# V and X1 products of a gated-scan attention kernel placed elsewhere in the step, with other banks, waits and fillers

## The diff under test

- V goes to bank 5 for even steps and bank 4 for odd ones (bank 2 for the last), and both V products of a pair are issued in the odd step, one before and one after `gate_of_h(t, 1)`. Each waits for the tile before the previous one to be copied, not for the previous one.
- The X1 branch uses bank 5, its three products are in steps 8, 10 and 12 with waits on the V copies, and it takes fewer passes: SCALE lies in the right-hand matrix, the maximum goes in as the bias of Exp, and Exp gives the sum.
- The first Q tile is copied by VectorE. The product of the next pair no longer waits for it. The pair (29, 30) goes to bank 1 and waits for ScalarE's last gate of half 0, the last Q to bank 3.
- The wait on the last tanh and the three wide filler products ahead of the last Q are gone, as are four fillers and two of four others in the set-up; three are added in step 2.
- Set-up: WhT and condT are copied by VectorE, two `x` loads are issued by ScalarE's queue, `turn_x(4)` comes at the end of step 1, and the transposes of Wq2 and Wk2 come after `gate_of_h(1, 1)`.

```diff
-    WARM_X, WARM_W, WARM_GATE, WARM_SETUP, WARM_STEP, WARM_TAIL = 24, 4, 4, 4, 1, 3
+    WARM_X, WARM_GATE, WARM_SETUP, WARM_EARLY, WARM_STEP = 24, 2, 4, 3, 1
...
-        ps_v = bank[5][:, 0:D + 1]
+        ps_v = [bank[n][:, 0:D + 1] for n in (5, 4, 2)]
...
-        ps_a1 = bank[4]
-        ps_q_first, ps_q_last = bank[4][:, 0:B], bank[1][:, 0:B]
-        ps_v_of = {T - 3: bank[4][:, 0:D + 1], T - 2: bank[0][:, 0:D + 1], T - 1: bank[7][:, 0:D + 1]}
+        ps_a1_q, ps_a1_k = bank[5][:, 2 * B:3 * B], bank[5][:, 3 * B:4 * B]
+        ps_a1_logits = bank[5][:, 2 * B:2 * B + T]
+        ps_q_first, ps_q_late, ps_q_last = bank[4][:, 2 * B:3 * B], bank[1][:, 0:PAIR * B], bank[3][:, 0:B]
...
+        def v_place(t):
+            return ps_v[2] if t == T - 1 else ps_v[t % 2]
...
-            load_x(1)
...
-            load_x(2)
...
             act.preload_act_table(ACT.Tanh)
+            for n in (1, 2):
+                t, steps = X_LOADS[n]
+                act.dma_start(x_nat[:, t:t + steps, :], x[:, t:t + steps, :]).then_inc(ld_x[n], DMA)
...
-            act.wait_ge(w_turned, 2)
-            act.activation(WhT[:, :], ps_w[1], ACT.Copy).then_inc(wT_ready, 1)
-            act.wait_ge(c_turned, 1)
-            act.activation(condT[:, :], ps_w[2], ACT.Copy).then_inc(condT_ready, 1)
...
-                if t == 4:
-                    keep_q(0)
...
-                if t == A1_STEP + 3:
+                if t == A1_STEP + 5:
                     act.wait_ge(a1_step, 2)
-                    act.activation(a1_e[:, :], a1_d[:, :], ACT.Exp, scale=SCALE).then_inc(a1_exp, 1)
+                    act.activation(a1_e[:, :], a1_x[:, :], ACT.Exp, bias=a1_st[:, 0:1], accum_out=a1_st[:, 1:2]
+                                   ).then_inc(a1_exp, 1)
...
+            dve.wait_ge(w_turned, 2)
+            dve.tensor_copy(WhT[:, :], ps_w[1]).then_inc(wh_ready, 1)
+            dve.wait_ge(c_turned, 1)
+            dve.tensor_copy(condT[:, :], ps_w[2]).then_inc(condT_ready, 1)
...
+                if t == V_LAG + 1:
+                    dve.wait_ge(q_done, 1)
+                    dve.tensor_scalar(of_batches(q_all, 0), by_place(ps_q_first), qk_sb[:, M_BIAS:M_BIAS + 1], None,
+                                      ALU.add).then_inc(q_first_kept, 1)
...
             def project_q(t, steps, ps):
                 x1_of(t + steps - 1)
-                if 1 <= t < T - 1:
-                    pe.wait_ge(q_kept, t)
+                if t == T - 1:
+                    pe.wait_ge(q_kept, T - 4)
+                elif t == T - 3:
+                    pe.wait_ge(th_ready[0], T)
+                elif t >= 1 + PAIR:
+                    pe.wait_ge(q_kept, t - 1)
...
-                elif t < T - 3:
-                    pe.wait_ge(v_kept, t)
+                elif t == T - 1:
+                    pe.wait_ge(th_ready[1], T)
+                elif t >= 2:
+                    pe.wait_ge(v_kept, t - 1)
...
             for t in range(T):
                 gate_of_h(t, 0)
 
                 if t % PAIR == 0:
                     gate_of_x(t, 1)
-                elif t + PAIR + 1 < T:
+                elif 3 <= t < T - PAIR - 1:
                     turn_x(t + PAIR + 1)
+                if t % PAIR == 1 and t > V_LAG:
+                    project_v(t - V_LAG)
+                if t == A1_STEP:
+                    pe.wait_ge(ld_a1, 5 * DMA)
+                    pe.wait_ge(v_kept, A1_STEP - V_LAG)
+                    pe.matmul(ps_a1_q, wq1_sb[:, :], condT[:, :], start=True, stop=True).then_inc(a1_proj, 1)
...
+                gate_of_h(t, 1)
...
                 if t == 1:
                     pe.wait_ge(ld_proj, 2 * DMA)
                     pe.transpose(ps_wqk[:, 0:D], wq2_sb[:, :], ident[:, :]).then_inc(wqk_turned, 1)
                     pe.transpose(ps_wqk[:, D:2 * D], wk2_sb[:, :], ident[:, :]).then_inc(wqk_turned, 1)
...
+                    turn_x(2 * PAIR)
                     keep_warm(WARM_SETUP, bank[4])
+                if t == 2:
+                    pe.wait_ge(cv_ready, 1)
+                    keep_warm(WARM_EARLY, bank[5])
...
-                if t >= V_LAG:
-                    project_v(t - V_LAG)
...
+                if t == V_LAG:
+                    project_v(0)
+                if t % PAIR == 1 and t >= V_LAG:
+                    project_v(t - V_LAG + 1)
+
+            project_q(T - 3, PAIR, ps_q_late)
             project_v(T - 2)
-            pe.wait_ge(th_ready[CH - 1], T)
-            keep_warm(WARM_TAIL, bank[2], BANK)
-            pe.wait_ge(th_ready[0], T)
             project_q(T - 1, 1, ps_q_last)
             project_v(T - 1)
```

More of the change, by code:

```diff
@@ L74, in build_gated_scan_then_diff_attention @@
         order = sb("order", [P, GI, G])
-        ones = sb("ones", [P, PAIR * BC])
+        scale_tile = sb("scale_tile", [P, T])
         bk_wide = sb("bk_wide", [D, B])
@@ L112, in build_gated_scan_then_diff_attention @@
         a1_q = sb("a1_q", [D, B])
-        a1_d = sb("a1_d", [B, T])
+        a1_x = sb("a1_x", [B, T])
         a1_e = sb("a1_e", [B, T])
-        a1_st = sb("a1_st", [B, 4])
+        a1_st = sb("a1_st", [B, 3])
         w_tile = sb("w_tile", [B, T])
@@ L152, in build_gated_scan_then_diff_attention @@
             sem(n) for n in ("ident_made", "order_made", "ones_made", "b_split", "leak_made", "ld_leak"))
-        w_turned, wT_ready, c_turned, condT_ready = (
-            sem(n) for n in ("w_turned", "wT_ready", "c_turned", "condT_ready"))
+        w_turned, wz_ready, wh_ready, c_turned, condT_ready = (
+            sem(n) for n in ("w_turned", "wz_ready", "wh_ready", "c_turned", "condT_ready"))
         cv_done, cv_ready = sem("cv_done"), sem("cv_ready")
@@ L165, in build_gated_scan_then_diff_attention @@
         q_done, v_done = sem("q_done"), sem("v_done")
-        q_kept, v_kept = sem("q_kept"), sem("v_kept")
+        q_first_kept, q_kept, v_kept = sem("q_first_kept"), sem("q_kept"), sem("v_kept")
         a1_proj, a1_q_ready, a1_prod_ready, a1_logits, a1_step, a1_exp, w_made, w_ready = (
@@ L246, in _ @@
             pool.memset(ones3[:, :], 1.0).then_inc(ones_made, 1)
-            pool.memset(ones[:, :], 1.0).then_inc(ones_made, 1)
+            pool.memset(scale_tile[:, :], SCALE).then_inc(ones_made, 1)
             for col, v in ((bq2_col, bq2), (bk2_col, bk2)):
@@ L310, in keep_q @@
                 act.wait_ge(q_done, t + 1)
-                ps = ps_q_first if t == 0 else ps_q_last if t == T - 1 else ps_q[:, (t - 1) % PAIR * B:][:, 0:B]
+                pair = ps_q_late if t >= T - 3 else ps_q
+                ps = ps_q_last if t == T - 1 else pair[:, (t - 1) % PAIR * B:][:, 0:B]
                 act.activation(of_batches(q_all, t), by_place(ps), ACT.Identity, bias=qk_sb[:, M_BIAS:M_BIAS + 1]
@@ L317, in _ @@
             act.wait_ge(w_turned, 1)
-            act.activation(WzT[:, :], ps_w[0], ACT.Copy).then_inc(wT_ready, 1)
-            act.wait_ge(w_turned, 2)
-            act.activation(WhT[:, :], ps_w[1], ACT.Copy).then_inc(wT_ready, 1)
-            act.wait_ge(c_turned, 1)
-            act.activation(condT[:, :], ps_w[2], ACT.Copy).then_inc(condT_ready, 1)
+            act.activation(WzT[:, :], ps_w[0], ACT.Copy).then_inc(wz_ready, 1)
             for t in range(T):
@@ L420, in keep_v @@
                 dve.wait_ge(v_done, t + 1)
-                dve.tensor_tensor(v_nat[:, t, 0:D + 1], ps_v_of.get(t, ps_v), cv[:, :], ALU.add).then_inc(v_kept, 1)
+                dve.tensor_tensor(v_nat[:, t, 0:D + 1], v_place(t), cv[:, :], ALU.add).then_inc(v_kept, 1)
             leak(0, 0)
@@ L433, in _ @@
                     leak(t + 1, 0)
+                if t == V_LAG:
+                    dve.wait_ge(cv_ready, 1)
+                    dve.wait_ge(row_ready, 2)
+                if t == V_LAG + 1:
[3 more added lines that the diff above has]
+                if t == A1_STEP:
+                    dve.wait_ge(ld_a1, 5 * DMA)
+                    dve.wait_ge(a1_proj, 1)
+                    dve.tensor_scalar(a1_q[:, :], ps_a1_q, bq1_col, None, ALU.add).then_inc(a1_q_ready, 1)
+                if t == A1_STEP + 2:
+                    dve.wait_ge(a1_proj, 2)
+                    dve.wait_ge(a1_q_ready, 1)
+                    dve.scalar_tensor_tensor(out=a1_prod[:, :], in0=ps_a1_k, scalar=bk1_col,
+                                             in1=a1_q[:, :], op0=ALU.add, op1=ALU.mult).then_inc(a1_prod_ready, 1)
+                if t == A1_STEP + 4:
+                    dve.wait_ge(a1_logits, 1)
+                    dve.tensor_reduce(a1_st[:, 0:1], ps_a1_logits, AX.X, ALU.max, negate=True).then_inc(a1_step, 1)
+                    dve.tensor_copy(a1_x[:, :], ps_a1_logits).then_inc(a1_step, 1)
                 if t >= V_LAG:
-                    if t == V_LAG:
-                        dve.wait_ge(cv_ready, 1)
-                        dve.wait_ge(row_ready, 2)
                     keep_v(t - V_LAG)
@@ L441, in _ @@
                     dve.wait_ge(ld_cols, 3 * DMA)
[L442 to L454, removed]
```

(61 more changed lines are left out.)

## The computation

```python
def step(h, z_t):                       # scan over 32 steps, h starts as cond
    gate = sigmoid(h @ Wh.T + z_t @ Wz.T + b)
    h_new = tanh(h * leak + gate * z_t)
    return h_new, h_new
x = x + hs
X = concatenate([cond broadcast over steps, x], -1)
Q1, K1 = cond @ Wq1 + bq1, cond @ Wk1 + bk1    # the same row for every step
Q2, K2 = x @ Wq2 + bq2, x @ Wk2 + bk2
V = X @ Wv + bv
A = softmax(Q2 K2^T * s) - alpha * softmax(Q1 K1^T * s)
x = x + A @ V
```

## The kernel as it stood

| | |
|---|---|
| median of 3 runs | 83.25 us |
| profiled execution | 83.18 us, of which the span shown in the profile is 81.4 us |
| TensorE busy | 73.8 us, 91% |
| VectorE, ScalarE, GpSimd busy | 55.6, 48.5, 37.3 us |
| granted TensorE clock, mean | 0.996 of full speed |
| a pair of steps in the middle, from one Q product to the next in the chain (37.78, 40.94, 44.09) | 3.16 and 3.15 us |
| the pairs with the X1 branch (21.29, 24.88, 28.27) | 3.59 and 3.39 us |
| first score product | starts at 61.68 us |

### Profiler output for the unedited kernel

One profiled execution on the slowest core, in us unless ns is written; L12 is line 12 of the kernel. 1 busy time (PEld: TensorE's weight loads), 2 busy tenths in 40 slices (PEclk: granted clock), 3 DMA queues, 4 the chain that ended last, 5 costly groups with the idle time before them and its releaser, 6 DMA issues.

```text
span 81.4 us, 2779 instructions
## 1 busy us (share of the span) xinstructions
PE 73.8 (91%) x989; PEld 63.5 (78%) x989; DVE 55.6 (68%) x269; ACT 48.5 (60%) x194; POOL 37.3 (46%) x92
## 2 busy tenths in 40 slices
PE   6998997699999999999999999999888979999920
PEld 6897996698988888888888888888666859778810
DVE  0365678388879898888788888978845988423130
ACT  4256566397776877877877888777742224550210
POOL 6902465426446554654555466456510298720000
PEclk9999999999999999999999999999999999999998
DMA  0579500111521431251161111111122300465565
GB/s 7 160 213 306 148 6 0 36 40 32 165 58 39 108 94 48 73 135 44 48 168 49 42 55 32 35 54 44 32 62 60 55 0 8 141 210 172 157 206 160
DMA packets 11583, 7.12 MB, mean 88 GB/s; under 512 B 1185, under 2 KB 10658, under 8 KB 11570
## 3 DMA queue, kind: packets, MB, share of 16 engines
q1 hardware_dynamic: 11330, 6.76, 29.2%
q0 software_dynamic: 96, 0.07, 0.6%
q10 hardware_dynamic: 144, 0.13, 0.5%
HBM read 2.76 MB, written 2.10 MB: 60 GB/s over the span
## 4 chain that ended last, share of the span: by engine, by line
PE 77%; DMA 4%; SPq 4%; DVE 4%; ACT 3%; issue 2%; DVEq 0%
PE bank L570 19%; PE bank L556 10%; PE bank L695 10%; PE bank L594 9%; PE bank L583 9%; PE bank L682 6%; DMA x_nat<-in_x_dram 4%; PE bank L549 4%; PE bank L674 4%; PE bank L535 3%; PE bank L561 2%; ACT q_all L312 2%; DVE gz L411 1%; DVE bank L416 1%; ACT hT L306 1%
## 5 line engine op out<-in xcount | busy, mean ns | idle before, releaser
L570 PE MATMUL bank<-hT,WhT 128*128 128x64 f32 x124 | 24.4, 278 | 0.2
L261 POOL TENSOR_TENSOR x1T<-zT,hT 128x128 f32<-128x128 f32 x31 | 14.2, 459 | 22.4 <-ACT hT L306 22.4
L570 PEld LDWEIGHTS bank<-hT,WhT 128*128 128x128 f32 x124 | 18.6, 190 | 4.0 <-ACT hT L306 2.4
L411 DVE SCALAR_TENSOR_TENSOR gz<-bank,zT 128x64 f32<-128x64 f32 x64 | 14.3, 224 | 7.4 <-ACT bank L301 5.4
L306 ACT ACTIVATE hT<-bank 128x64 f32<-128x64 f32 x64 | 14.4, 225 | 7.1 <-DVE bank L416 4.8
L301 ACT ACTIVATE bank<-bank 128x64 f32<-128x64 f32 x64 | 13.7, 214 | 6.6 <-PE bank L570 4.4
L312 ACT ACTIVATE q_all<-bank,qk_sb 128x128 f32<-128x128 f32 x32 | 15.1, 478 | 1.2 <-PE bank L583 1.2
L416 DVE TENSOR_TENSOR bank<-leak_h,gz 128x64 f32<-128x64 f32 x64 | 14.8, 231 | 1.1
L406 DVE TENSOR_TENSOR leak_h<-hT,leak_tile 128x64 f32<-128x64 f32 x62 | 14.9, 240 | 0.0
L256 POOL COPY x_by_group<-x1T 128x128 f32<-128x128 f32 x32 | 13.4, 418 | 2.9 <-DVE x1T L470 0.9
L556 PE MATMUL bank<-zT,WzT 128*128 128x128 f32 x64 | 14.3, 305 | 0.0
(11 more groups left out here) (92 smaller groups left out, 79.4 us busy)
## 6 DMA issues: line engine op xcount, KB each, us to landing
v_rows<-v_nat SPq DMA_DIRECT2D x32, 64.0 KB
x_nat<-in_x_dram SPq DMA_DIRECT2D x7, 256.0 KB, 3.2
out_dram<-x_nat SPq DMA_DIRECT2D x7, 256.0 KB, 2.5
x_nat<-in_x_dram SPq DMA_DIRECT2D x2, 128.0 KB, 2.8
out_dram<-x_nat SPq DMA_DIRECT2D x2, 128.0 KB, 2.4
W_sb<-in_L_cond_W_dram ACTq DMA_DIRECT2D x1, 128.0 KB, 2.9
wv_sb<-in_L_cond_Wv_dram SPq DMA_DIRECT2D x1, 128.0 KB, 2.9
wq_sb<-in_L_cond_Wq_dram SPq DMA_DIRECT2D x2, 64.0 KB, 3.0
```

The source lines that it names most:

```text
L261: pool.tensor_tensor(x1T[:, t, :], zT[:, t, :], hT[:, t, :], ALU.add).then_inc(x1_ready, 1)
L411: dve.scalar_tensor_tensor(out=half(gz, c), in0=ps_th[c], scalar=1.0, in1=half(zT[:, t, :], c), op0=ALU.add, op1=ALU.mult).then_inc(gz_rea ...
L570: pe.matmul(of_step(ps_u[c], t), WhT[:, :], half(last, c), start=False, stop=True, skip_group_check=True).then_inc(u_ready[c], 1)
```

## A guess before measuring

Until about 59 us the scan binds: TensorE's full queue in even steps, the ScalarE and VectorE loop in odd ones. Start 1.6, X1 0.3, middle 0.8 and end 1.0 sum to 3.7 us: 79.5 us, 8 in 10 between 78.0 and 81.3.

## Timing with the edit

Run time went up by 6.8%.

The changed kernel takes 90.11 us (median of 4 runs, 88.42 to 91.92) against 83.37 us. Two of its runs lie more than 1.5% above its fastest and are left out of the ratio; the other two, 88.42 and 89.58, are 1.068 times as long as the kernel before (95% interval 1.054 to 1.083). The forecast was 79.5 us. The profiled execution took 89.58 us, with a span of 87.7 us after 81.4 us.

The account below looks back on a forecast made before the run.

Parts of the forecast that it names:

- The start: Steps 1 to 5 of half 0's product: 8.33 us where four loops take 6.3; 1.6 of those 2.0 us were to go.
- The transposes, the qk products and fillers stay: In the start: the work assumed to remain, so that 1.6 us of the 2.0 us were taken as gain.
- the wait on the first Q copy: In the start: TensorE's 1.10 us wait ahead of the second Q tile's product, to be dropped, within the 1.6 us.
- The steady pair: Middle of the scan: an even and an odd step, 0.06 us less a pair, 14 pairs, 0.8 us.
- about 1.50, the loop itself: Even step of the middle: without V no longer full, it falls from 1.54 us to this.
- its queue was forecast to fill 1.53: Odd step of the middle: the second V product fills TensorE's queue to about 1.53 us; VectorE's delays may stay.
- The X1 branch: Its two pairs take 3.59 and 3.39 us against 3.16, 0.66 us too much; 0.3 us was to come back.
- its products find room in the even steps: X1 branch: products move one by one into even steps that V has left, for 0.3 us.
- The end: Without three wide fillers and with a free bank, scores start some 1.0 us earlier relative to the last tanh.
- The scores and outputs behind them should only shift: After the end's 1.0 us gain: the scores and outputs were to move earlier without other change.
- The forecast's own warning: Fewer fillers lower the clock at the start or ahead of the scores: some 85 us; slower by over 1%, 0.03.

## Review

### Why the prediction was wrong

The main cause is the set-up: two `x` loads issued first, the copies of WhT and condT on VectorE, and six fillers fewer, which are small products without a use, there to keep TensorE busy. With these alone undone the kernel took 86.0 us (84.3 to 86.2) instead of 90.1 (88.4 to 91.9): 4.1 of the 6.7 us by which the change made it slower. In the traces step 6 then comes 4.5 us earlier, at 16.14 instead of 20.63 us; a part of that was lost again in that execution, as the granted clock fell to 0.50 during the scores. The rest lies in the order of the V and X1 products and in the end. With the set-up undone, putting both V products and the three products of the X1 branch behind half 1's product gave 84.2 us, and one V product a step again 83.6 us. That is still not below the 83.2 us of the kernel before, though the scores start 1.8 us earlier, since the end takes 2.4 us longer.

**The start was forecast 1.6 us faster; the trace shows 3.0 us slower.** The step that failed was "The transposes, the qk products and fillers stay": six fillers of the set-up don't stay, and the sum has no term for when the data comes and in what order VectorE works. Three parts act together. Two x loads of together 384 KB, issued ahead of the small ones, bring the leak column at 6.5 us, where it was used at 4.97 us before. The copies of WhT and condT, moved to VectorE, stand behind the operations on that column, so that the first product of the scan waits for something it doesn't need: 0.99 us, and the first gate's tanh comes at 8.14 instead of 6.30 us. And TensorE, with this wait and one of 0.56 us for `cond` and with six fillers fewer, runs at about half its rate until 13.6 instead of 5.6 us (four fillers in 0.43 us, where they later take 0.23). With the loads alone moved, in the kernel before, only 0.6 us were lost, as the copies didn't depend on the column, and with the fillers there TensorE was at full speed from 4.41 us. With the fillers alone put back, step 0 to 6 fell from 12.49 to 10.14 us. With the loads alone put back, the kernel took 85.7 us in three of four executions and 88.6 us in the one with a trace. The fillers are what goes with the rate: in the seven traces with all of them TensorE is at full speed from 4.4 to 6.3 us on, in the three without it is slow until 13.2 to 14.4 us (0.63 to 0.64 us for the two transposes). One of these three was at full speed from 4.2 us and fell to 0.50 at 7.6 us, after TensorE had stood idle for 2.00 us for condT. Whether the fillers always prevent it isn't shown: with them put back and the data late, two of four executions still took 90.2 to 90.4 us, and neither has a trace. In the changed kernel the granted clock beside the transposes of 0.63 us at 12.29 is printed as 1.00, but the trace has no record of it before 13.61 us.

**Dropping the wait on the first Q copy was worth most of what was forecast.** TensorE had waited 1.10 us ahead of the second Q product until the first Q tile was copied, and the forecast took 1.6 us from step 1 to 5, this wait with them. With the set-up alone undone this way takes 7.06 us between the gates, against 8.26 before: 1.2 us, with no such wait left in the trace. The mechanism was right and the term 0.4 us too large; it was buried under the effects above.

**The steady pair was forecast 0.06 us shorter; it is 0.17 us longer,** 1.2 us over steps 14 to 30. The forecast took the odd step for nearly fixed at 1.62 us, and that held in the changed kernel: 1.61 us from gate to gate, before and after. The step that failed is that the even step falls from 1.54 to "about 1.50, the loop itself": it takes 1.71 us. V ahead of half 1's product in odd steps moves half 1 from 0.52 to 0.73 us behind half 0. GpSimd's addition, which follows half 1, moves with it, and VectorE's sum in the next even step starts just as this addition ends, in the kernel before (44.09 us) as in the changed one (49.37 us). The leak product ahead of the sum takes 0.39 instead of 0.21 us, and beside an addition it ends 0.08 to 0.09 us after the addition does in the steady steps of both kernels, which points to VectorE waiting for that end; what would make it wait isn't shown. Beside a copy on GpSimd the lengthening is smaller: with both V products behind half 1's product, VectorE's sum begins 0.04 us behind the copy (51.99 us), takes 0.33 instead of 0.22 us and ends 0.02 us before the copy does. Moving both V products behind half 1's product took the cost of the addition away in part, and brought another: the distance was 0.45 us and the even step 1.63 us, but a V with its filler takes 0.34 us of the queue, and the odd step became 1.68 us long, with TensorE setting its end, where its queue was forecast to fill 1.53. The pair still took 3.31 us. With one V a step it took 3.16 us again, in the same two banks. So the second bank neither costs nor gives anything here; the balance of the steps decides.

**The X1 branch was forecast 0.3 us cheaper; steps 6 to 14 became 1.4 us longer.** The step that failed is that its products find room in the even steps. They stand ahead of half 1's product there, behind waits on V copies, and V products wait for X1 results in the same queue; fewer passes on VectorE and ScalarE don't help against that. Half 1 falls 1.0 us behind half 0, and three pairs take 3.8 us each, where before two took 3.5. With V behind half 1's product they took 3.47 us, with the X1 products behind it too 3.31 us, nothing above the other pairs.

**The end: 1.0 us forecast, 0.85 measured, and all of it given back.** The scores start 4.63 instead of 5.48 us after the gate of step 30. "The scores and outputs behind them should only shift" failed: from there to the end it takes 21.20 instead of 19.72 us, of which holes in TensorE's score products are 1.62 against 0.58 us. In the changed kernel the holes are 11 + 8 + 64 + 4 + 41 = 128 products apart, each with a weight load: 256 instructions. The distance is the same with the fillers of the start put back (17 + 8 + 64 + 4 + 35 = 128) and those of the end (20 + 8 + 64 + 4 + 32 = 128). Each of the 17 holes in the ten traces ends 1.2 to 1.6 us after a transfer of 16 KB on the instruction queue has ended, which points to TensorE waiting for this load. Such a transfer begins at 60.30 us in the kernel before, 1.4 us ahead of the scores, and at 67.48 us in the changed one, 1.0 us behind their start. Why it begins later isn't settled. It isn't the earlier start of the scores: with the end's wait and fillers put back the holes were 1.73 and 0.66 us.

**The forecast's own warning was right and got too little chance.** It named a slow TensorE "at the start or ahead of the scores" as the way to a slower end, some 85 us, at 3%. The start was the place, and the slow rate cost 2.35 us between steps 0 and 6. The rest of the 6.7 us came from what the forecast didn't name: late data, the steps' balance and the end. The trace of before had the warning: half rate until 5.6 us (four fillers in 0.43 us, later in 0.23), and fillers around the products in just that stretch.

### What to carry to other kernels

When a set-up is reordered, write for each operation of the first chain which transfer lands last ahead of it in its engine's order, not only what it reads: a copy moved behind a wait inherits that wait, as condT's did here, at 7.02 us behind a column used at 6.52. Fillers at the start are judged by the durations of the same product early and late, not by TensorE's busy share, nor by a clock row that is full where the trace has no record. In a loop of several engines, anything set ahead of the second half's product moves everything that follows that half, here an addition on GpSimd at whose end VectorE's critical sum starts (49.37 us); and a step that takes a second product must have room for it wherever it stands.

### What the runs showed of the hardware

- Four fillers of TensorE took 0.43 us at 12.72 us in the changed kernel, where in the kernel before they took 0.23 us at 6.89, and two transposes took 0.63 us at 12.29 and 0.39 us at 15.22, while the row printed the granted clock as full: the trace has no record of it before 13.61 us. Where it has one, with the same set-up, it is 0.50 from 7.6 to 14.4 us and two transposes take 0.64 us at 12.44.
- Of identical kernels some executions take some 3 us more (85.6 and 88.6 us; 87.1 and 90.3 us). The profiled execution of 88.56 us had the slow stretch, that of 87.15 us had not; the others have no trace.
- The clock can also fall late: with the set-up undone it fell to 0.50 from 66.1 to 69.5 us, behind a hole of 1.62 us in the scores; with holes of 1.6 to 1.7 us there in three other traces it did not.
- A float32 column of 512 bytes was used at 6.1 to 6.7 us in the four traces with 384 KB issued ahead of it on another queue, and at 4.9 to 5.1 us in the six without.
- Two operations of VectorE took longer beside GpSimd's: the leak product 0.39 us where it began 0.14 us behind an addition (49.05 us), against 0.22 us with nothing of GpSimd beside it, and the sum 0.33 instead of 0.22 us where it began 0.04 us behind a copy (51.99 us in the run with both V products behind half 1's product).
- TensorE's holes "issue" in the scores stand 256 instructions apart where there are two, are 0.34 to 1.73 us long, more than most terms of the forecast, and end 1.2 to 1.6 us after a 16 KB load of instructions has ended.
